# Biased attention: the first pair's q and k and all outputs from SBUF to SBUF, values projected transposed

## What was changed

For the first pair, `keep_first` copies q and k straight from the tile `parts` into the pair's buffer, in half rows, 12 transfers on the queues of SyncE and ScalarE. The terms are stored to memory only in `attend`, then pair 1 is loaded, and the early weights wait for both pairs. `load_pair` has four transfers in place of six. Values are projected like q and k (channels on the partitions), get their bias in ScalarE, and are turned by TensorE and copied by ScalarE and VectorE. Each pair's output goes from SBUF straight to its place in `slot`, which `project_out` turns; only the last transpose waits for the last of these transfers.

```diff
 def load_pair(sp, g, pair):
     row = pair % BATCH * OWN + pair // BATCH * BIAS_DH
-    rows = 3 * BIAS_DH
+    sem, rows = g.s_qk[pair % 2], 3 * BIAS_DH
+    sp.dma_start(g.k_pair[:, pair % 2, :],
+                 g.k_terms[row:row + BIAS_DH].rearrange("d t s -> (d t) s").unsqueeze(0).to_broadcast([3, rows, SEQ])).then_inc(sem, 16)
     for n in range(3):
-        sp.dma_start(g.q_pair[n * rows:(n + 1) * rows, pair % 2, :], g.q_terms[row:row + BIAS_DH].rearrange("d t n -> (d t) n"))\
-          .then_inc(g.s_qk[pair % 2], 16)
-        sp.dma_start(g.k_pair[n * rows:(n + 1) * rows, pair % 2, :], g.k_terms[row:row + BIAS_DH, n:n + 3, :]).then_inc(g.s_qk[pair % 2], 16)
+        sp.dma_start(g.q_pair[n * rows:(n + 1) * rows, pair % 2, :],
+                     g.q_terms[row:row + BIAS_DH, n].unsqueeze(1).to_broadcast([BIAS_DH, 3, SEQ])).then_inc(sem, 16)
+
+def keep_first(eng, g, u, which):
+    rows, cols = 3 * BIAS_DH, slice(u * CH, (u + 1) * CH)
+    for n in range(3):
+        if which == 0:
+            eng.dma_start(g.q_pair[n * rows:(n + 1) * rows, 0, cols],
+                          g.parts[0:BIAS_DH, u, 0, n].unsqueeze(1).to_broadcast([BIAS_DH, 3, CH])).then_inc(g.s_qk[0], 16)
+        else:
+            eng.dma_start(g.k_pair[n * rows:(n + 1) * rows, 0, cols], g.parts[0:BIAS_DH, u, 1]).then_inc(g.s_qk[0], 16)
...
 project, sync:
                 for u in range(2):
                     sp.wait_ge(s_p3, u * 2 + 2)
                     cols = slice(u * CH, (u + 1) * CH)
-                    sp.dma_start(g.q_terms[:, :, cols], parts[:, u, 0]).then_inc(s_st, 16)
-                    sp.dma_start(g.k_terms[:, 0:3, cols], parts[:, u, 1]).then_inc(s_st, 16)
-                    sp.dma_start(g.k_terms[:, 3:5, cols], parts[:, u, 1, 0:2]).then_inc(s_st, 16)
-                sp.wait_ge(s_st, NCH * 16 * STORES)
-                load_pair(sp, g, 0)
-                load_pair(sp, g, 1)
+                    keep_first(sp, g, u, 0)
+                    if u == 0:
+                        keep_first(sp, g, u, 1)
                 sp.wait_ge(s_own, 32)
 project, tensor:
-                pe.wait_ge(s_in, 16 * INS)
                 for u in range(2):
-                    pe.matmul(p_v[u][:], g.ones[0:1, :], bv[:], start=True, stop=False)
                     for i in range(BATCH):
-                        for j in range(MIXED_TILES):
-                            ...
+                        mm = pe.matmul(p_v[u][i * OWN:(i + 1) * OWN, :], w[:, 2, :], xT[:, u, i, :], start=True, stop=True)
+                    mm.then_inc(s_vm, 1)
+                pe.wait_ge(s_own, 32)
+                for u in range(2):
+                    pe.wait_ge(s_vw, u + 1)
+                    for j in range(MIXED_TILES):
+                        mm = pe.transpose(p_t[u][:, j * P:(j + 1) * P], vT[:, u, j * P:(j + 1) * P], g.ident[:])
                     mm.then_inc(s_v, 1)
 project, scalar:
                 for u in range(2):
-                    act.wait_ge(s_v, u + 1)
-                    ...
+                    if u == 1:
+                        act.wait_ge(s_p3, 4)
+                        keep_first(act, g, 1, 1)
+                    act.wait_ge(s_vm, u + 1)
+                    act.activation(vT[:, u], p_v[u][:], ACT.Identity, bias=bias[:, 2:3], scale=1.0).then_inc(s_vw, 1)
+                act.wait_ge(s_v, 1)
+                for i in range(BATCH):
+                    act.activation(g.v_all[:, i, 0:MIXED_TILES].rearrange("p j h d -> p j (h d)"),
+                                   p_t[0][:].rearrange("p (j i n) -> p j i n", j=MIXED_TILES, i=BATCH)[:, :, i], ACT.Copy)
 project, vector:
+                dve.wait_ge(s_v, 2)
+                for i in range(BATCH):
+                    dve.tensor_copy(g.v_all[:, i, MIXED_TILES:TB].rearrange("p j h d -> p j (h d)"),
+                                    p_t[1][:].rearrange("p (j i n) -> p j i n", j=MIXED_TILES, i=BATCH)[:, :, i])
 attend, sync:
-                    sp.dma_start(g.mixed[bass.ds(pair, 1), :, :].rearrange("a (p t) d -> p (a t d)", t=TB),
-                                 out[:].rearrange("p n t d -> p (n t d)")).then_inc(s_st, 16)
+                    half = pair % 2 * (P // 2)
+                    sp.dma_start(g.slot[half:half + P // 2, pair // 2, :], out[:].rearrange("p n t d -> p (n t d)")).then_inc(s_st, 16)
...
-                for sem in s_qk:
-                    sp.wait_ge(sem, QK)
+                for u in range(2):
+                    cols = slice(u * CH, (u + 1) * CH)
+                    sp.dma_start(g.q_terms[:, :, cols], g.parts[:, u, 0]).then_inc(g.s_terms, 16)
+                    sp.dma_start(g.k_terms[:, :, cols], g.parts[:, u, 1]).then_inc(g.s_terms, 16)
+                sp.wait_ge(g.s_terms, 64)
+                load_pair(sp, g, 1)
+                sp.wait_ge(s_qk[0], 12 * 16)
+                sp.wait_ge(s_qk[1], 64)
                 g.early.issue(sp)
                 sp.wait_ge(s_s, TB)
                 load_pair(sp, g, 2)
...
-                sp.wait_ge(s_st, PAIRS * 16)
                 ph.clear_before(sp)
 project_out, sync:
-                        sp.wait_ge(s_t, b * 2)
-                        sp.dma_start(slot[:, u], rows[bass.ds(c * CH, CH), :].rearrange("(j p) n -> p j n", p=P))\
-                          .then_inc(s_slot[u], 16)
 project_out, tensor:
-                        pe.wait_ge(s_slot[u], b * 16 + 16)
                         pe.wait_ge(s_tc, b * 2)
                         for j in range(MIXED_TILES):
-                            mm = pe.transpose(p_t[u][:, j * P:(j + 1) * P], slot[:, u, j, :], g.ident[:])
+                            if (u, j) == (1, MIXED_TILES - 1):
+                                pe.wait_ge(g.s_slot, 16 * BIAS_HEADS)
+                            mm = pe.transpose(p_t[u][:, j * P:(j + 1) * P], slot[:, u * MIXED_TILES + j, :], g.ident[:])
```

More of the change, by code:

```diff
@@ L334, in _ @@
                 sp.sem_clear(g.s_experts)
-                for sem in g.s_qk:
+                for sem in (*g.s_qk, g.s_terms, g.s_slot):
                     sp.sem_clear(sem)
@@ L368, in project @@
         w = ph.sb("w", [P, 3, OWN])
-        bias = ph.sb("bias", [P, 2])
+        bias = ph.sb("bias", [P, 3])
         bias_q = ph.sb("bias_q", [P, 1])
-        bv = ph.sb("bv", [1, CH])
         gates = ph.sb("gates", [P, 2])
@@ L379, in project @@
         rest = ph.sb("rest", [P, 2, CH])
-        parts = ph.sb("parts", [P, 2, 2, 3, CH], BF16)
+        parts = g.parts
+        vT = ph.sb("vT", [P, 2, CH])
         p_q = [ph.ps(f"q{i}", [P, CH]) for i in range(2)]
         p_v = [ph.ps(f"v{i}", [P, CH]) for i in range(2)]
-        s_in, s_first, s_m, s_w, s_r, s_v, s_vc, s_st = (
-            ph.sem(n) for n in ("in", "first", "m", "w", "r", "v", "vc", "st"))
+        p_t = [ph.ps(f"t{i}", [P, CH]) for i in range(2)]
+        s_vm, s_vw = ph.sem("vm"), ph.sem("vw")
+        s_in, s_first, s_m, s_w, s_r, s_v = (ph.sem(n) for n in ("in", "first", "m", "w", "r", "v"))
         s_p1, s_p2, s_p3 = ph.sem("p1"), ph.sem("p2"), ph.sem("p3")
@@ L387, in project @@
         s_xT, s_own = ph.two("xT"), ph.sem("own")
-        INS = 4
-        STORES = 3
+        INS = 3
         with nc.Block() as block:
@@ L394, in _ @@
                 sp.dma_start(w[:], g.dram["L0_attn_wT"][:, :, :]).then_inc(s_first, 16)
-                sp.dma_start(bias[:], g.dram["L0_attn_bqk"][:, :]).then_inc(s_first, 16)
+                sp.dma_start(bias[:], g.dram["L0_attn_bqkv"][:, :]).then_inc(s_first, 16)
                 for u in range(2):
                     sp.dma_start(xT[:, u], g.dram["L0_attn_xT"][:, u]).then_inc(s_xT[u], 16)
-                sp.dma_start(bv[:], g.dram["L0_attn_bv_row"][:, :]).then_inc(s_in, 16)
                 sp.dma_start(raw_bias[:], g.dram["L0_attn_bias"][:, :]).then_inc(s_in, 16)
@@ L428, in _ @@
                         mm.then_inc(s_m, 1)
-                pe.wait_ge(s_in, 16 * INS)
                 for u in range(2):
-                    pe.matmul(p_v[u][:], g.ones[0:1, :], bv[:], start=True, stop=False)
                     for i in range(BATCH):
-                        for j in range(MIXED_TILES):
-                            at = (i * MIXED_TILES + j) * OWN
-                            mm = pe.matmul(p_v[u][:, at:at + OWN], xT[:, u, i, j * P:(j + 1) * P], w[:, 2, :], start=False,
-                                           stop=(i == BATCH - 1 and j == MIXED_TILES - 1))
+                        mm = pe.matmul(p_v[u][i * OWN:(i + 1) * OWN, :], w[:, 2, :], xT[:, u, i, :], start=True, stop=True)
[5 more added lines that the diff above has]
+                        mm = pe.transpose(p_t[u][:, j * P:(j + 1) * P], vT[:, u, j * P:(j + 1) * P], g.ident[:])
                     mm.then_inc(s_v, 1)
@@ L458, in _ @@
                 for u in range(2):
-                    act.wait_ge(s_v, u + 1)
-                    act.activation(g.v_all[:, :, u * MIXED_TILES:(u + 1) * MIXED_TILES].rearrange("p i j h d -> p i (j h d)"),
```

(30 more changed lines are left out.)

## What the kernel has to compute

```python
Q = (x @ Wq.T + bq).reshape(Bb, Tt, H, hd).transpose(0, 2, 1, 3)      # H = 16, hd = 8
K = (x @ Wk.T + bk).reshape(Bb, Tt, H, hd).transpose(0, 2, 1, 3)
V = (x @ Wv.T + bv).reshape(Bb, Tt, H, hd).transpose(0, 2, 1, 3)
scores = jnp.einsum('bhqd,bhkd->bhqk', Q, K) / jnp.sqrt(jnp.float32(hd))
...
scores = scores + jax.nn.sigmoid(et_gate) * tp + is_gate              # tp: the bias by distance
attn = jax.nn.softmax(scores, axis=-1)
context = jnp.matmul(attn, V)
context = context.transpose(0, 2, 1, 3, 4).reshape(Bb, Tt, D)
return context @ Wo.T + bo
```

## Baseline

| | |
|---|---|
| time, median of 3 runs | 1417.79 us (1415.28 to 1421.01) |
| the profiled execution | 1417.92 us, span 1416.1 us on its slowest core |
| spans of the 8 cores | 1402.4 to 1416.1 us |
| busy over the span | PE 84%, DVE 69%, ACT 55%, POOL 36% |
| TensorE in 58 to 112 us | 17.6 of every 18 us busy, granted clock 1.00 |
| granted clock in 9.7 to 36.3, 36.3 to 58 and 328 to 337 us | 0.70, 0.82, 0.65 |
| q terms to memory, issue to landing | 3.0 to 3.1 us |
| k terms to memory, issue to landing | 3.4 to 5.4 us |
| one pair's output to memory, issue to landing | 1.4 to 3.1 us, median 1.5 |

### Profiler output for the unedited kernel

How to read it: one execution, slowest core, us unless ns; L and a number is a source line. 1 busy time by engine, 2 the same in 40 slices (tenths; PEclk the granted TensorE clock), 3 DMA queues, 4 the chain that set the end, 5 groups by cost and what they waited for, 6 DMA issues and landing times. The chain is left out here.

```text
span 1416.1 us, 39130 instructions; the slowest of 8 cores (1402.4 to 1416.1 us)
## 1 busy us (share of the span) xinstructions
PE 1187.0 (84%) x15647; PEld 817.4 (58%) x15647; DVE 974.5 (69%) x2047; ACT 785.6 (55%) x1297; POOL 505.5 (36%) x420
## 2 busy tenths in 40 slices
PE   5999999994849998888575789889888899789984
PEld 3566666663526775566343456656666666566663
DVE  2888888884357426666344778878888878878862
ACT  2788888883314333355322456667666666567662
POOL 0000000002100004000104787677776877767740
PEclk7899999997768999799677899999999999999996
DMA  5400000001300000000200223333333333333220
GB/s 166 115 19 19 20 19 19 20 12 44 92 3 1 1 0 1 1 3 3 89 14 1 64 79 92 88 80 88 84 98 81 84 93 82 98 78 83 55 65 12
DMA packets 70805, 73.17 MB, mean 52 GB/s; under 512 B 25867, under 2 KB 44577, under 8 KB 70370
## 3 DMA queue, kind: packets, MB, share of 16 engines
q1 hardware_dynamic: 70626, 70.68, 19.1%
HBM read 34.39 MB, written 2.95 MB: 26 GB/s over the span
## 5 line engine op out<-in xcount | busy, mean ns | idle before, releaser
L3092 POOL TENSOR_TENSOR loc_rot<-loc_rot,loc_part 128x512 f32<-128x512 f32 x120 | 153.6, 1281 | 149.2 <-DVE loc_part L2804 148.2
L2623 PE MATMUL loc_p_w<-local_wqkv,loc_sT 128*128 128x512 f32 x360 | 194.1, 631 | 6.7 <-DVE loc_part L2804 3.0
L634 DVE CUSTOM_DVE_ANT_0 att_biased<-att_p_s,time_bias 128x1024 f32<-128x1024 f32 x128 | 156.3, 1222 | 43.5 <-ACT att_probs L684 28.3
L3100 POOL TENSOR_TENSOR loc_rnorm<-loc_floor,minus_half 128x16 f32<-128x16 f32 x60 | 173.5, 2904 | 0.2
L684 ACT ACTIVATE att_probs<-att_biased,att_least 128x1024 f32<-128x1024 f32 x128 | 147.5, 1152 | 46.9 <-DVE att_least L634 43.0
L575 PE MATMUL att_p_t<-ident,att_probs 128*128 128x128 f32 x1024 | 142.5, 277 | 6.8 <-DVE att_pT L642 5.5
L575 PEld LDWEIGHTS att_p_t<-ident,att_probs 128*128 128x128 f32 x1024 | 118.2, 142 | 43.2 <-issue 15.8
L2802 DVE TENSOR_TENSOR loc_rot<-loc_p_w,local_table 128x512 f32<-128x512 f32 x120 | 82.3, 686 | 87.9 <-ACT loc_square L2963 79.1
L2963 ACT ACTIVATE loc_square<-loc_p_w 128x512 f32<-128x512 f32 x120 | 69.3, 607 | 83.8 <-PE loc_p_w L2623 83.6
L721 POOL COPY att_v<-v_all 128x64 f32<-128x64 f32 x16 | 3.8, 237 | 271.9 <-PE att_p_o L587 271.9
L642 DVE COPY att_pT<-att_p_t 128x512 f32<-128x512 f32 x128 | 87.8, 686 | 2.9 <-PE att_p_t L575 2.9
(11 more groups left out here) (426 smaller groups left out, 2545.7 us busy)
## 6 DMA issues: line engine op xcount, KB each, us to landing
loc_vw<-loc_v SPq DMA_DIRECT2D x478, 64.0 KB, 2.0
local_wqkv<-in_L_ffn_Wqkv SPq DMA_DIRECT2D x36, 256.0 KB, 3.7
local_wo<-in_L_ffn_Wo SPq DMA_DIRECT2D x6, 512.0 KB, 4.8
q_pair<-q_terms SPq DMA_DIRECT2D x48, 48.0 KB
k_pair<-k_terms SPq DMA_DIRECT2D x48, 48.0 KB
local_w<-in_L_ffn_W1p SPq DMA_DIRECT2D x6, 384.0 KB, 3.0
prj_xT<-in_L_attn_xT SPq DMA_DIRECT2D x2, 1024.0 KB, 9.2
expert_w<-in_L_ffn_w SPq DMA_DIRECT2D x1, 2048.0 KB, 11.2
```

The source lines that it names most:

```text
L634: dve.tensor_tensor_reduce(biased[:, t % 2, :], p_s[t % 2][:], g.time_bias[:, TB - 1 - t:TB - 1 - t + SEQ], 1.0, -NEG, ALU.add, ALU.min, l ...
L2623: pe.matmul(p_w[n % 2][:], sT[:, step % 2, 0:P], ly.wqkv[:, side(step), m * CH:(m + 1) * CH], start=True, stop=True)\
L3092: pool.tensor_tensor(rot[:, m], rot[:, m], part[:, m], ALU.add).then_inc(s_add, 1)
L3100: pool.tensor_tensor(rnorm[:, half], floor_[:, half], g.minus_half[:, 0:LOCAL_HEADS], ALU.pow).then_inc(s_pow, 1)
```

## On the chip

Change in run time: +1.0%.

The kernel became slower: 1432.25 us median of 5 runs against 1420.12 us for the kernel before on the same chip, a ratio of 1.0103 with a 95% interval of 1.0081 to 1.0125. The changed kernel itself was not run on that chip, and the kernel before took 1416.0 to 1432.4 us in the five runs that count there, so whole times decide little and stages of the profiled executions are compared.

What follows compares the result with a forecast made beforehand. The prediction took load issue at the first stage's head and the output's memory round trip at its end as the limits: attention 2.3 us plus end 5 us gave 7.3 us, hence 1410.0 us, range 1403.5 to 1414.5.

Steps and rivals of the forecast that it cites:

- The sum's terms: First stage: attention gains 9.3 - 7 = 2.3 us, the stage's end 5 us; together 7.3 us.
- the third pair's late loads: Attention, behind the early weights on SyncE's queue: TensorE waits about 6 us, and a slower clock costs perhaps 1.
- The first score: Head of the first stage: first score at 27 us instead of 36.34, 9.3 us earlier.
- the early weights: Attention, SyncE's queue: issue delayed to about 11.5 us after the first score, then 23.1 us of issue.
- the loads' own issue and landing: Third pair's loads, behind the early weights: four issues and a landing, 6 us.
- The end of the stage: End of first stage: seven of eight transposes no longer wait; the chain behind the first turn ends 5 us earlier.
- The first turn of the outputs: Output projection: first turn at about 330 us, put 1.3 us behind the last transfer's issue.
- the second pair stalling on late stores of the terms to memory: Attention, strongest other way: second pair stalls 10 us or more, time about 1421 us; chance of slower 0.04.

## Afterwards

### Why the prediction was wrong

**What made the kernel slower.** The cause lies in a stage that the change doesn't touch: the multilevel attention takes 158.8 us in place of 141.4 (mean of the cores). TensorE's instructions arrive in blocks of 16 KB, about 256 instructions (125 fetches for a stream of 32,054). The new projection of values has 88 instructions fewer, so every later fetch falls at another place of the program. In this stage the value matmuls of a tile issue 16 instructions in 0.111 us, 256 in one burst; a fetch that begins at 640.45 us, in the middle of such a burst, leaves TensorE idle for 1.57 us until 642.86, and on this core six of the eight tiles have such a stop. The mean granted clock of the stage is lower as well (0.86 for 0.90): most tiles that took 12.3 to 12.8 us take 14 to 17. With 88 idle wait instructions put into the changed kernel's TensorE stream and nothing else altered, the stage took 141.4 us; the kernel before with 168 added (256 less 88) took 157.4 us in it. The change so lost 17.3 us there, against 2.9 us won ahead of it. Both the stops and the lower clock cost: at a granted clock of 1.00 a tile with one stop took 14.33 us for 12.26, and one without a stop, at a mean granted clock of 0.87, took 13.0 for 11.3. Over the whole stage their shares were not measured apart; both came and went together in the runs with added waits, and why the clock fell is not shown.

The Trainium skill, page "Runtime: NRT & Kernel Launch", section "Instruction fetch mechanics", says that instructions come in 16 KiB blocks of 256 and that the cost of crossing a boundary is "mostly hidden". The size agrees with the trace (125 fetches, 2.05 MB); that it is hidden does not hold in the changed kernel's bursts, where the measured stop is 1.57 us, and the measurement decides.

**The sum's terms.** The prediction added what the head and the end of the first stage would gain and took off what the third pair's late loads would lose, 7.3 us in all. The step that failed was to end the sum at the end of the first stage, as if the later stages would keep their time: the multilevel attention lost 17.3 us. A second miss lies in the size of the sum's own terms:

- The first score was put 9.3 us earlier. It came 10.2 us earlier between the two slowest cores (26.13 for 36.34 us); over all cores attention starts 7.7 us earlier.
- The third pair's loads stand behind the early weights on SyncE's queue, which was to cost a wait of 6 us and 1 us for the clock. The mechanism was right, the size too small: the third pair starts 27.2 us behind the second in place of 17.9, 9.3 us lost. On the slowest core the early weights were issued from 12.3 us behind the first score, where 11.5 were put, and took 26.9 us to issue (38.44 to 65.36 us), where 23.1 were put; the loads' own issue and landing took the 6 us that were put (65.41 to 71.45). With the weights issued in two parts the loss was gone.
- The end of the stage was put 5 us earlier and came 3.9 us earlier. The first turn of the outputs in the output projection came 2.2 us behind the last transfer's issue, where 1.3 us had been put; 1.5 us of it lie between the end of that issue and the next phase's first instruction.
- So the first stage won 2.9 us in place of 7.3. By that alone the time would have been 1414.9 us (an estimate: 1417.79 less 2.9), just above the predicted range of 1403.5 to 1414.5; 1432.25 us lies far above it for the stage that wasn't looked at.
- The prediction gave the kernel a chance of 0.04 to be slower, by way of the second pair stalling on late stores of the terms to memory. It became slower another way: from attention's start to the second pair it took 25.5 us for 26.0.

### What to carry to other kernels

Count the instructions that a change adds to or takes from an engine's stream. The change moves every later fetch against the program, and a later stage that issues a burst faster than the next block comes can then stop in the middle of it; where a loop's round is close to a whole number of blocks, as here, it does so in round after round. So compare stage by stage, those that the change doesn't touch included, and shift the stream with idle instructions before blaming the change itself. Work moved out of a prologue into a shared queue must be counted against the next deadline on that queue.

### What the runs showed of the hardware

A burst's 256 instructions go in 1.81 us where nothing stops them (in the kernel before from 631.47 to 633.28 us). Behind the start of the fetch of 640.45 us the changed kernel started 86 more, the last at 641.07 us, and the next only at 642.86, 2.4 us after the fetch had begun; the six stops of this core came 65 to 88 instructions behind the start of a fetch. Not every fetch in a burst costs a stop: in the seventh tile one came with 82 instructions left on this core, and none followed. From tile to tile TensorE runs 504 to 512 instructions (the first five intervals), close to two blocks, so two fetches fall into each tile (in the kernel before at 621.35, 627.32, 633.38 and 640.03 us) and nearly keep their place. All eight cores lose, 13 to 21 us each.

A transfer of a pair's output from SBUF to SBUF was no quicker than the store to memory: 0.60 us to issue and 1.9 us to land, where the store took 0.35 and 1.5 us (medians). So the gain at the end does not come from a faster transfer; that it comes from the second transfer, the load back from memory, which was dropped, is argued and was not tried alone.

A wait for a semaphore that is already there is not free on TensorE's queue. With 88 instructions of such waits put behind the wait for the first input, they ran one every 0.106 us, 9.3 us in all, and the first matmul came at 13.14 us, where it came at 8.89 in the changed kernel without them (both core 0); the attention started 4.3 us later (mean of the cores).
